# Attention maxima by blocks of 32 queries, turned on VectorE, and their store ahead of the regrouping

### What does this kernel compute?

```python
h = _layernorm(x) * (1 + ca) + sa
q = (h @ Wq.T).reshape(B, S, NH, DK).transpose(0, 2, 1, 3)    # 8, 16, 512, 8
k, v = h @ Wk.T, h @ Wv.T                                      # 8, 512, 8
dist = softmax(einsum('bhqd,bkd->bhqk', q, k) * DK ** -0.5)
x = x + ga * einsum('bhqk,bkd->bhqd', dist, v).transpose(0, 2, 1, 3).reshape(B, S, 128)
h = _layernorm(x) * (1 + cb) + sb
logits = h @ router_w.T                                        # two of 8 experts, softmax of the two
x = x + gb * sum_of_two(weight * (gelu(h @ w1[e].T + b1[e]) @ w2[e].T + b2[e]))
```

### What does the change do?

A maximum unit now takes one block of 32 queries for four heads, one head in each quarter, where it took 128 queries of one head. The column of a unit is at an even place of a tile of 128 by 32 whose odd columns are zero. VectorE turns that tile by blocks of 32 by 32 into `neg_max_T`, right after its first reduction of the next group's loop; TensorE's turn and ScalarE's copy of the maxima are gone. GpSimd splits 128 by 32 elements where it split 16 by 128. The store reads every second partition, 64 pieces of 32 bf16 elements where there were 16 of 128. The turn of the attention sums, which shared a bank and a wait with the turn of the maxima, is a unit of its own, a quarter of a group later. SyncE issues the store of the maxima first in each group, then the regrouping, then all operand loads at once.

```diff
         att = [sb(f"att{p}", [128, T, D]) for p in (0, 1)]
-        neg_max = [sb(f"neg_max{p}", [128, G * T]) for p in (0, 1)]
-        neg_max_T = [sb(f"neg_max_T{p}", [G * T, 128]) for p in (0, 1)]
-        max_rest = [sb(f"max_rest{p}", [G * T, 128]) for p in (0, 1)]
-        max_parts = [sb(f"max_parts{p}", [G * T, 3, 128], BF16) for p in (0, 1)]
+        neg_max = [sb(f"neg_max{p}", [128, QUAD]) for p in (0, 1)]
+        neg_max_T = [sb(f"neg_max_T{p}", [128, QUAD]) for p in (0, 1)]
+        max_rest = [sb(f"max_rest{p}", [128, QUAD]) for p in (0, 1)]
+        max_parts = [sb(f"max_parts{p}", [128, 3, QUAD], BF16) for p in (0, 1)]
         att_u = [sb(f"att_u{p}", [128, S]) for p in (0, 1)]
...
         PIECES = CHUNK[1] * T
-        tail_sum = sem("tail_sum")
+        tail_sum, pad_set, max_turned = sem("tail_sum"), sem("pad_set"), sem("max_turned")
         late_loaded = [sem(f"late_loaded{n}") for n in range(PIECES)]
...
 
-            units = [("maximum", 0, n // G, n % G) for n in range(G * T)] + [("maxima turned", 0)]
-            units += [("maximum", 1, n // G, n % G) for n in range(G * T)]
+            units = [("maximum", n // (G * T), n // G % T, n % G) for n in range(2 * G * T)]
             for g in range(GROUPS):
...
                             units.append(("maximum", g + 2, s, j))
-                        if s == 0 and j == 1 and g + 1 < GROUPS:
-                            units.append(("maxima turned", g + 1))
+                        if s == 1 and j == 1 and batch_at(g, 1) is not None:
+                            units.append(("sums turned", batch_at(g, 1)))
                         if s == 1 and j == 3 and batch_at(g, 1) is not None:
...
 
-        COPIED = ("maxima turned", "sums turned", "heads turned", "rows turned", "ranks")
+        COPIED = ("sums turned", "heads turned", "rows turned", "ranks")
         IN_LOOP, EARLY = range(LAST - 1), range(CHUNK[0] - 1)
...
                         at = QUAD * blk + 24
-                        eng.dma_start(Q[buffer_of(g)][at:at + 1, heads_of(g), :], max_parts[g % 2][:, blk, :]).then_inc(shift_loaded[g % 2], 16)
+                        eng.dma_start(Q[buffer_of(g)][at:at + 1, heads_of(g), :], max_parts[g % 2][0:128:2, blk, :]).then_inc(shift_loaded[g % 2], 16)
 
...
                     b = g // NG + 1
-                    refill = g % NG == 0 and 2 <= b < B
-                    if refill:
-                        eng.wait_ge(pv_done, START + g * T * 2)
-                        load_operands(eng, b, b % 2, batch_loaded, 0, 1)
-                    if 0 < g < GROUPS - 2:
-                        regroup(g - 1)
                     if g + 1 < GROUPS:
                         shift(g + 1)
-                    if g == GROUPS - 2:
+                    if 0 < g < GROUPS - 1:
                         regroup(g - 1)
-                    if refill:
-                        load_operands(eng, b, b % 2, batch_loaded, 1, 3)
+                    if g % NG == 0 and 2 <= b < B:
+                        eng.wait_ge(pv_done, START + g * T * 2)
+                        load_operands(eng, b, b % 2, batch_loaded)
                 regroup(GROUPS - 2)
...
                     for q in range(128 // QUAD):
-                        at = 128 * s + QUAD * q
-                        ins = eng.matmul(ring_bank(*unit)[QUAD * q:QUAD * (q + 1), :], Q[buffer_of(g)][:, g % NG * G + j, at:at + QUAD],
+                        at = QUAD * (s * G + j)
+                        ins = eng.matmul(ring_bank(*unit)[QUAD * q:QUAD * (q + 1), :], Q[buffer_of(g)][:, g % NG * G + q, at:at + QUAD],
                                          K[buffer_of(g)][:, 0, :], start=True, stop=True, tile_position=(0, QUAD * q))
                     ins.then_inc(ring_full, 1)
-
-                def sums_turned(eng, b, to):
-                    for t in range(T):
-                        ins = eng.transpose(to[:, NH * t:NH * (t + 1)], sums_T[b % 2][:, 128 * t:128 * (t + 1)], ident[0:NH, 0:NH])
-                    return ins
-
-                def turn_maxima(g):
-
-                    wait_taken(eng, "maximum", g, T - 1, G - 1)
-                    b = batch_at(g - 1, 1)
-                    if b is not None:
-                        for p in (0, 1):
-                            eng.wait_ge(regrouped[p], START + (b + 1) * (NG // 2) * REGROUPS)
-                    wait_free(eng, "maxima turned", g)
-                    if b is not None:
-                        sums_turned(eng, b, ring_bank("maxima turned", g)[:, 128:])
-                    eng.transpose(ring_bank("maxima turned", g)[0:G * T, 0:128], neg_max[g % 2][:], ident).then_inc(ring_full, 1)
 
...
                     wait_free(eng, "sums turned", b)
-                    sums_turned(eng, b, ring_bank("sums turned", b)).then_inc(ring_full, 1)
+                    for t in range(T):
+                        ins = eng.transpose(ring_bank("sums turned", b)[:, NH * t:NH * (t + 1)], sums_T[b % 2][:, 128 * t:128 * (t + 1)],
+                                            ident[0:NH, 0:NH])
+                    ins.then_inc(ring_full, 1)
 
...
                         maximum(g, n // G, n % G)
-                    if g == 0:
-                        turn_maxima(0)
                 eng.wait_ge(row_out, START + B)
...
                                 scores(g, s, j // 2)
+                            if s == 1 and j == 1 and batch_at(g, 1) is not None:
+                                turn_sums(batch_at(g, 1))
                             if s == 1 and j == 3 and batch_at(g, 1) is not None:
...
                                 values(g - 1, T - 1, j // 2)
-                            if s == 0 and j == 1 and g + 1 < GROUPS:
-                                turn_maxima(g + 1)
                 for u in range(2):
...
 
-                def copy_sums(b, turned):
+                def sums_out(b):
+                    wait_full(eng, "sums turned", b)
                     if b >= 2:
                         eng.wait_ge(recip_done, START + b - 1)
-                    return nc.scalar.copy(sums[b % 2][:].rearrange("p t h -> p (t h)"), turned)
-
-                def maxima_out(g):
-                    wait_full(eng, "maxima turned", g)
-                    if g >= 2:
-                        eng.wait_ge(max_split, START + (g - 1) * 4)
-                    b = batch_at(g - 1, 1)
-                    if b is not None:
-                        copy_sums(b, ring_bank("maxima turned", g)[:, 128:128 + T * NH])
-                    nc.scalar.copy(neg_max_T[g % 2][:], ring_bank("maxima turned", g)[0:G * T, 0:128]).then_inc(ring_copied, 1)
-
-                def sums_out(b):
-                    wait_full(eng, "sums turned", b)
-                    copy_sums(b, ring_bank("sums turned", b)[:, 0:T * NH]).then_inc(ring_copied, 1)
+                    nc.scalar.copy(sums[b % 2][:].rearrange("p t h -> p (t h)"), ring_bank("sums turned", b)[:, 0:T * NH]).then_inc(ring_copied, 1)
 
...
                 for b in range(B):
-                    if b == 4:
-                        maxima_out(0)
                     eng.wait_ge(row_done, START + b + 1)
...
                         for u in range(2):
+                            if s == 1 and u == 1 and batch_at(g, 1) is not None:
+                                sums_out(batch_at(g, 1))
                             if s == 2 and u == 0 and batch_at(g, 1) is not None:
...
                             exponentials(g, s, u)
-                            if s == 0 and u == 0 and g + 1 < GROUPS:
-                                maxima_out(g + 1)
                             if s == 0 and u == 1 and g > 0:
...
                     wait_full(eng, "maximum", g, s, j)
-                    eng.tensor_reduce(neg_max[g % 2][:, j * T + s:j * T + s + 1], ring_bank("maximum", g, s, j), AX.X, ALU.max,
+                    at = 2 * (s * G + j)
+                    eng.tensor_reduce(neg_max[g % 2][:, at:at + 1], ring_bank("maximum", g, s, j), AX.X, ALU.max,
                                       negate=True).then_inc(ring_used, 1)
+
+                def turn_maxima(g):
+
+                    wait_taken(eng, "maximum", g, T - 1, G - 1)
+                    if g >= 2:
+                        eng.wait_ge(max_split, START + (g - 1) * 4)
+                    eng.transpose(neg_max_T[g % 2][:], neg_max[g % 2][:]).then_inc(max_turned, 1)
 
...
 
-                    if b < LAST:
-                        wait_taken(eng, "maxima turned", (b + 1) * NG + 2)
-                    else:
-                        wait_taken(eng, "sums turned", b)
+                    wait_taken(eng, "sums turned", b)
                     if b >= 2:
...
                                   line[:, 0:E, None].to_broadcast([128, E, E]), ALU.is_lt).then_inc(lower_set, 1)
-                for g in (0, 1):
-                    for n in range(G * T):
-                        take_maximum(g, n // G, n % G)
+                for p in (0, 1):
+                    eng.memset(neg_max[p][:], 0.0).then_inc(pad_set, 1)
```

(12 more changed lines are left out.)

### What did one profiled run look like?

One profiled execution on the slowest core, in us unless ns is written; L12 is line 12 of the kernel. 1 busy time (PEld: TensorE's weight loads), 2 busy tenths in 40 slices (PEclk: granted clock), 3 DMA queues, 4 the chain that ended last, 5 costly groups with the idle time before them and its releaser, 6 DMA issues.

```text
span 602.9 us, 21092 instructions
## 1 busy us (share of the span) xinstructions
PE 539.6 (90%) x7707; PEld 332.9 (55%) x7707; DVE 506.0 (84%) x1156; ACT 443.1 (74%) x756; POOL 323.9 (54%) x581
## 2 busy tenths in 40 slices
PE   2669999999999999999999999998599999899970
PEld 2222344444554544554544555453299998799970
DVE  5977999989989989988989989998757777656687
ACT  5683588878888888887878988888655555467771
POOL 2624011034456667677567577677127767765570
PEclk9988999999999999999999999999989999999995
DMA  6289500120120230220130140011222223232645
GB/s 194 65 276 361 140 9 10 45 68 9 46 67 19 60 79 23 56 83 23 50 89 19 32 112 19 23 29 40 53 66 85 83 79 102 82 95 66 206 140 179
DMA packets 49876, 49.44 MB, mean 82 GB/s; under 512 B 15616, under 2 KB 44336, under 8 KB 49056
## 3 DMA queue, kind: packets, MB, share of 16 engines
q1 hardware_dynamic: 42256, 36.89, 22.2%
q0 software_dynamic: 4320, 9.38, 4.8%
q10 hardware_dynamic: 3200, 1.84, 1.0%
HBM read 29.40 MB, written 17.10 MB: 77 GB/s over the span
## 4 chain that ended last, share of the span: by engine, by line
PE 52%; SPq 10%; POOL 9%; DVE 8%; issue 7%; DMA 7%; ACT 3%; DVEq 1%; POOLq 0%; ACTq 0%
PE ps L1058 10%; PE ps L1171 10%; PE ps L1091 9%; PE ps L1182 9%; PE ps L1102 9%; SPq L959 5%; DMA Q<-max_parts 4%; POOL h_sorted L813 2%; SPq L949 2%; PE ps L1129 1%; DVE neg_max L1399 1%; PE ps L1162 1%; ACT P L1274 1%; DMA k_parts<-parts 1%; SPq L960 1%
## 5 line engine op out<-in xcount | busy, mean ns | idle before, releaser
L1399 DVE TENSOR_REDUCE neg_max<-ps 128x1 f32<-128x512 f32 x512 | 326.2, 687 | 32.3 <-PE ps L1058 31.5
L1274 ACT ACTIVATE P<-ps,zero 128x1024 f32<-128x1024 f32 x256 | 280.8, 1119 | 60.2 <-PE ps L1091 59.5
L1058 PE MATMUL ps<-K,Q 128*32 128x512 bf16 x2048 | 193.7, 382 | 4.1 <-DVE neg_max L1399 3.7
L1091 PE MATMUL ps<-Q,K 128*32 128x512 bf16 x2048 | 155.5, 379 | 10.3 <-DMA Q<-max_parts 9.9
L1102 PE MATMUL ps<-P,V 128*32 128x256 f32 x2048 | 155.4, 380 | 0.4 <-ACT P L1274 0.4
L1626 POOL DMA_INDIRECT y_rows<-P,to_now x71 | 74.2, 1045 | 61.6 <-DVE P L1458 29.4
L1325 ACT ACTIVATE parts<-ps,parts 128x128 f32<-128x128 f32 x228 | 65.2, 372 | 43.8 <-PE ps L1171 43.8
L1058 PEld LDWEIGHTS ps<-K,Q 128*32 128x32 bf16 x2048 | 54.6, 97 | 65.8 <-DVE neg_max L1399 15.6
L1091 PEld LDWEIGHTS ps<-Q,K 128*32 128x32 bf16 x2048 | 53.1, 97 | 67.0 <-DMA Q<-max_parts 16.8
L1102 PEld LDWEIGHTS ps<-P,V 128*32 128x32 f32 x2048 | 60.8, 110 | 49.5 <-ACT P L1274 1.3
L813 POOL DMA_INDIRECT h_sorted<-diag,slot x64 | 65.6, 1026 | 33.7 <-POOL max_parts L79 16.5
(11 more groups left out here) (242 smaller groups left out, 563.0 us busy)
## 6 DMA issues: line engine op xcount, KB each, us to landing
Q<-q_parts SPq DMA_DIRECT2D x24, 384.0 KB
xs<-h_sorted SPq DMA_DIRECT2D x71, 72.0 KB
W<-w_t SPq DMA_DIRECT2D x2, 2048.0 KB, 11.3
q_parts<-parts SPq DMA_DIRECT2D x8, 384.0 KB, 3.9
Q<-y_rows SPq DMA_DIRECT2D x6, 512.0 KB, 4.2
diag<-att_u SPq DMA_DIRECT2D x128, 16.0 KB
Q<-max_parts SPq DMA_DIRECT2D x96, 4.0 KB
out<-Q SPq DMA_DIRECT2D x6, 256.0 KB, 2.3
```

The source lines that it names most:

```text
L1058: ins = eng.matmul(ring_bank(*unit)[QUAD * q:QUAD * (q + 1), :], Q[buffer_of(g)][:, g % NG * G + j, at:at + QUAD], K[buffer_of(g)][:, 0, : ...
L1091: ins = eng.matmul(to, K[p][:, 1, at:at + QUAD], Q[p][:, first:first + 2, some], start=True, stop=True, tile_position=(0, QUAD * q))
L1274: nc.scalar.activation(P[s % 2][:, :, HALF * u:HALF * (u + 1)], bank(2 * u, 2).rearrange("p (j t) -> p j t", j=G), ACT.Exp, bias=zero[:], ...
L1399: eng.tensor_reduce(neg_max[g % 2][:, j * T + s:j * T + s + 1], ring_bank("maximum", g, s, j), AX.X, ALU.max, negate=True).then_inc(ring_u ...
```

### How fast was the old version?

| | before |
|---|---|
| median of 3 runs | 605.35 us (603.11 to 605.85) |
| the profiled execution | 604.72 us, its span 602.9 us |
| PE busy | 539.6 us, 90% |
| DVE busy | 506.0 us, 84% |
| ACT busy | 443.1 us, 74% |
| GpSimd (POOL) busy | 323.9 us, 54% |
| chain that ended last, by engine | PE 52%, SPq 10%, POOL 9%, DVE 8%, issue 7%, DMA 7%, ACT 3% |

### Faster or slower?

The edit saved 3.2% of the run time.

The changed kernel took 585.82 us (584.64 to 588.16, 10 runs) against 605.6 us before (601.57 to 607.73, 10 runs). The ratio is 0.9683, with a 95% interval from 0.9656 to 0.9709: 3.2% faster.

The account below looks back on a forecast made before the run. The prediction took TensorE's fixed order of work in attention as the bound, with VectorE close behind. It summed 605.35 - 9.0 (turn) - 9 (waits) + 3 (VectorE's turn) + 3 (sums' unit) to about 593 us, range 585 to 601 us.

Parts of the forecast that it names:

- The rival: Attention: VectorE becomes the pace with the added turn, small pieces keep the waits, 609 us; slower by over 0.5% had 0.04.
- The turn leaves TensorE: TensorE's stream in attention: 32 turns of the maxima at 0.28 us each go away, saving 9.0 us.
- VectorE's added turn: VectorE in attention: 32 turns of 0.1 to 0.2 us, some 5 us, of which about 3 us should show.
- The sums in a unit of their own: TensorE's stream in attention: a break for the separate sums, some 3 us of cost over eight batches by estimate.
- The waits for the stored maxima: First score product's waits, 9.9 us in all: store lands about 3 us earlier, saving 9 us.
- The later operand loads have more than a group of slack: SyncE's queue in attention: operand loads issued later still have over a group of slack; no cost in the sum.

### Why was the prediction right in direction and short in size?

The prediction was 593 us, a gain of about 12 us, with a range of 585 to 601 us; the kernel took 585.8 us against 605.6 us before, a gain of 19.8 us. The main cause, as forecast in kind, is that TensorE's fixed order sets the pace of attention, and the change took about 9 us of work (the turn of the maxima) and about 10 us of waits (for the stored maxima) out of it. The runs show both. With the turn moved to VectorE and SyncE's old order kept, the kernel took 594.9 us against 607.7 us (ratio 0.9799), and its waits stayed. With the new order of SyncE's transfers alone it took 601.6 us against 607.7 us (ratio 0.9912). With the whole change and a turn put back on TensorE, its result unused, it took 594.4 us against 606.2 us (ratio 0.9824), where the changed kernel is at 0.9683. So TensorE's own turn (with ScalarE's copy) is worth 1.4%, and the rest of the change, which is the new order together with the shorter hand-over of the maxima through VectorE, 1.8%, twice what the order gave by itself. The two gains measured singly, 12.8 and 6.1 us, do come near the 19.8 us, but the parts are not independent.

The measured time is only 0.8 us inside the range. The sum was short because two costs of 3 us were set too high and the waits too low; part of that was offset by late loads and by a lower clock, neither of which was in the sum. The rival, in which VectorE becomes the pace and the 64 small pieces keep the store late (609 us), is refuted in both parts by the steps below.

Step by step, where a group's length, or spacing, is the time from one of ScalarE's copies of the attention result to the next, 31 of them in the kernel, and a quiet group is one in which TensorE has no other work and no wait:

- **The turn leaves TensorE: 9.0 us forecast, 9.3 us found in the spacings.** The forecast took the recorded 0.28 us of one turn, 32 times. A quiet group went from 10.68 to 10.36 us, and the timeline with a turn put back shows 0.32 us between the neighbours. The turn stood in 29 of the 31 spacings, which makes 9.3 us; for all 32 turns it would be 10.2 us, by estimate.
- **VectorE's added turn: 3 us of cost forecast, none found.** This is the cost that failed most clearly. VectorE's turn takes 0.20 us, 6.5 us in all, and VectorE's idle time before the reductions went from 32.3 to 13.9 us. Still, the changed kernel with the turn made twice on VectorE had quiet groups of 10.36 us and took 587.1 us, with a ratio to the kernel before of 0.9653 against 0.9683. By our reading the reason is this: VectorE reduces a unit in about 0.60 us when it has catching up to do (eight in 4.81 us in the trace before) while TensorE delivers one every 0.65 us (10.36 us for sixteen), and the ring of three banks takes up the rest. The Trainium skill, page "VectorE: DVE Perf Modes", section "The three transpose paths" and its rules, says that VectorE turns 32 by 32 blocks only, and is the fastest path for them; the trace agrees as far as it goes, with 204 ns for four blocks on VectorE against 277 ns recorded and 320 ns spent for the turn of 128 by 16 on TensorE.
- **The sums in a unit of their own: 3 us of cost forecast, about 1 us found.** The two spacings around the turn of the sums were 11.25 and 11.44 us with the new order alone, where the sums share a unit with the maxima. In the changed kernel with a turn of the maxima put back on TensorE they were 10.91 and 11.92 us. The sum is 0.14 us longer, seven times in the loop, 1.0 us.
- **The waits for the stored maxima: 9 us forecast, about 10 us found, for the reason given.** The reason (the store stood behind 3.3 us of regrouping) was right: with the new turn but the old order the waits stayed at 10.5 us, and with the new order alone they fell to 3.3 us; in the changed kernel they are 1.7 us. The size was read too small. The group with a wait of 0.84 us took 12.27 us and 11.25 us without it, and the waits of 0.76 and 1.17 us cost 0.94 and 1.35 us: each costs 0.18 us more than the idle time of the row, by our reading because the row lets the idle time begin only at the modelled end of the last product before it, when the next one could have been started. Twelve waits, 9.9 us by the rows, cost about 12.1 us (9.9 + 12 x 0.18); of these 2.1 us (1.7 + 2 x 0.18) are left in two waits, one of 1.5 us ahead of the last group's scores and one of 0.22 us behind late loads (the next point).
- **"The later operand loads have more than a group of slack": wrong.** Issued last in their group, the loads have next to none. In the changed kernel V is issued at 207.24 us and the first maximum unit of the new batch waits for it until 216.34 us; that group took 13.01 us against 11.59 us in its neighbours of the same kind, a loss of 1.4 us, of which 0.4 us is the second wait counted above. With the new order alone three groups lost 4.1 us, which, with 1.4 us at the lower clock, is why the order alone gave so little. The shorter hand-over through VectorE and GpSimd is what starts the loads early enough: the first of them is issued 5.6 us after the group's copy (202.00 - 196.40) instead of 6.7 us (210.74 - 204.00), since the store ahead of them is issued 1.9 us after VectorE's turn began instead of 2.9 us after TensorE's (204.76 - 201.84). With the short hand-over and the turn put back on TensorE no group waited for V. This link of the two parts was not in the sum.
- **The last group** got 1.1 us longer (10.10 to 11.21 us). TensorE's clock fell there, as the last section shows; the prediction had nothing on it.

The sum over the 31 spacings is then 9.3 + 10.0 - 1.0 - 1.0 - 1.1 = 16.2 us, against 16.6 us measured. The 2.5 us outside them in the profiled spans are within what the start and the end vary by among these kernels. The rest is spread between executions: the kernel before took 601.6 to 609.9 us over all rounds.

### What carries over to other kernels?

When one engine works through a fixed order and is never out of work, price each item by what it does to the distance of its neighbours, here 0.32 us for a turn recorded as 0.28 us, and look for another engine that has gaps rather than low busy time: VectorE, reducing nearly all of the time, took the same work at no cost that shows. In a queue that issues transfers in order, put the small one that is needed next ahead of the ones that can wait, but then follow every transfer that was moved back to its own reader, since a transfer issued far ahead may still land just in time. Test the parts of a change one by one: here the order of the queue gave under a third of the gain by itself (6.1 of 19.8 us), although it ends waits worth about 10 us, because it had a cost that the other part removed.

### What did the runs show of the hardware?

- **A small transfer issued behind large ones landed late.** In the kernel before, a store of the maxima, 12 KB in three transfers, issued from 210.29 to 212.28 us, let TensorE go at 213.85 us, 1.6 us later. In the changed kernel one was issued from 208.42 us on behind 1.4 MB of loads:

```profile
207.24 0.35 SPq L156 DMA_DIRECT2D V<-v_cols  x1
208.42 1.82 SPq L948 DMA_DIRECT2D Q<-max_parts  x3
...
216.34 0.40 PE L1052 MATMUL ps<-K,Q 128*32 128x512 bf16 x4 [0.35 <-DMA V<-v_cols]
...
216.95 0.62 PE L1068 MATMUL ps<-Q,K 128*32 128x512 bf16 x8 [0.22 <-DMA Q<-max_parts]
```

  It let TensorE go only at 216.95 us, 6.7 us after its last issue ended. The Trainium skill, page "DMA: Bandwidth & Descriptors", section "Queues, rings and completion order", says that what one engine issues goes into one set of rings, each of which is consumed in order; the trace agrees, with this store, which let TensorE go 6.7 us after its last issue, and with the 8 KB of sums that, in the kernel with a third of the loads ahead of the regrouping, landed 3.3 us after their issue.

- **64 pieces of 64 bytes instead of 16 of 256 did no harm.** The packets of the hardware queue rose from 42256 to 46864 and the three transfers of a store still took about 1.8 us to issue; with the new turn and the old order the waits for them were 10.5 us against 9.9 us before.

- **TensorE's clock fell in the last group of the faster kernel.** Stretches of 4 us of the changed kernel (busy time of each engine, granted clock, share of the transfer engines, GB/s):

```profile
403.00:407.00 4.00, 1.68 (x24) 0.66 (x20) 3.28 (x9) 2.77 (x4) 2.46 (x4) 1.00 0.14 35
407.00:411.00 4.00, 4.00 (x48) 1.75 (x44) 2.08 (x6) 2.55 (x3) 0.00 (x0) 0.57 0.17 45
```

  TensorE had worked 1.68 of 4 us, waiting for VectorE's rows; then the granted clock was 0.57, mostly the lower of its levels, 1.2 and 2.4 GHz. The kernel before had a like gap in that group (1.81 of 4 us) and kept 1.00 behind it; the group took 10.10 us. With the new order alone the clock fell to 0.64 and the group took 11.51 us. With the new turn alone TensorE worked 1.66 of 4 us (412 to 416 us), the clock stayed at 1.00 and the group took 9.81 us. The Trainium skill, page "TensorE: Matmul & The Clock Gate", section "The HAM clock gate", says that the clock follows how busy TensorE has been; the trace agrees with that, and shows that a gap of the same kind may or may not bring the fall.
